# Graph layers on one core: 16 small numbers per group kept as bytes and loaded to registers four to a word

## The chip, the cores and the metric

The kernel runs on one core of a Trainium2 chip. A core has TensorE (PE: matmuls, with a separate track for weight loads, PEld), VectorE (DVE), ScalarE (ACT), GpSimd (POOL) and SyncE (SP), and 16 DMA engines. The metric is device time in microseconds, the median of the runs shown.

## The reference, cut to what matters

6250 nodes of 128 numbers, 206250 edges sorted by their target node. A first round of attention (8 heads of 16 channels) is added to x and normalised; a second round takes the mean of the neighbours, weighted by `edge_weight`, mixes it with x, and normalises again.

```python
hi = x[src] @ w1
hj = x[tgt] @ w2
e = leaky_relu(hi + hj, 0.3) * a
logits = e.reshape(-1, 8, 16).sum(-1)
seg_max = segment_max(logits, tgt, 6250)
exp = jnp.exp(logits - seg_max[tgt])
attn = exp / segment_sum(exp, tgt, 6250)[tgt]
x = _layernorm(x + segment_sum(hi.reshape(-1, 8, 16) * attn[:, :, None], tgt, 6250))
...
enhanced = segment_sum(x[src] * edge_weight[:, None], tgt, 6250)
counts = segment_sum(edge_weight, tgt, 6250)
x = _layernorm(x + mix(x, enhanced / counts))
```

## The kernel before

Nodes are cut into 49 tiles of 128, edges into 1612 tiles of 128. The edges are sorted by target, so one list of 1664 steps pairs each edge tile with the node tiles that it reaches; a step is one edge tile and one node tile. Sixteen steps (K) make a group, there are 104 groups, and buffers of rows and one-hot matrices form a ring of four groups. Each engine's program writes out the first four groups, then loops 25 times over a body of four groups (`groups`, L256 to L263), a lap; the last groups of a round are written out again.

Which node tile a step has is known only at run time. VectorE computes it in the preamble into one row on one partition, `node_tile_row`, 16-bit numbers (L842, L849). At the start of each group an engine loads the 16 numbers of the group from there into its registers with one TENSOR_LOAD, and uses each as an address: `node_tiles` at L536 for PE (which tile of `hj` is added at L556) and at L987 for DVE (which tile of `acc` a sum goes to, L1002 and L1023). In the second round PE loads 16 other numbers a group, the places of the edge tiles' rows in the ring (`places`, L651, from `place_row`, masked at L1179), and DVE the node tiles again.

Every engine works through its own list in order. The order in the attention round is written by hand:

- POOL gathers the source rows of each step by an indirect DMA (`gather`, L435 to L445, 16 a group). The gathers of group G wait until `idx_g` is ready, made by DVE three groups ahead, and until PE has summed the group that had the same buffers (L440).
- ACT makes the one-hot matrices S (L711, L715) and copies their transposes (L722).
- PE (`weave`, L609) transposes S (L531), adds the gathered row and the target's row in PSUM (L552 with the identity, L556 with the transposed one-hot), transposes logits and maxima (L568 to L593), and sums the messages of the group three back (L605).
- DVE (`weave`, L1025) begins a group with the last product of the group three back (L1012), then the register load (L988), the rescale of the first node tile (L1002, L1004), and the sixteen sums into `acc` (L1023), spread among the group's relu, reduction and addition (L908, L916, L924), the scans for the running maximum (L938 to L965) and the products (L1012).

A sum waits until the sum before the last is done, and PE's sums wait for DVE's to empty PSUM (L602). In the second round PE has only the sums (L672), DVE makes one-hots times weight (L1196) and adds (L1023), and POOL gathers as before. Between the rounds and at the end, `final` normalises (L1104 to L1176), with the part of POOL at L401.

Of the kernel before, what the change touches and what calls it, by code (L numbers as in the profile page):

```python
# [30 lines left out]
def graph_kernel(nc, x, src, dst, edge_weight, w1, w2, a, out):  # L31
    fp32, bf16, i32, i16 = mybir.dt.float32, mybir.dt.bfloat16, mybir.dt.int32, mybir.dt.int16
    ALU, ACT, AX = mybir.AluOpType, mybir.ActivationFunctionType, mybir.AxisListType
    ds = bass.ds
# [7 lines left out]
    ET, NT = -(-E // P), -(-N // P)  # L42
    K = 16
    NG = -(-(ET + NT - 1) // K)
    NS = NG * K
    SM = NS // P
    NA = NT + 1
    B, J = 4, K // 4
    RING = 4
# [34 lines left out]
    with ctx:  # L84
        def sb(name, shape, dt=fp32):
            return ctx.enter_context(nc.sbuf_tensor(name, shape, dt))
# [24 lines left out]
        node_tile_row = sb("node_tile_row", [1, NS + K], i16)  # L111
# [3 lines left out]
        src_idx = sb("src_idx", [P, NS + 3 * K], i16)  # L115
# [42 lines left out]
        flat_hj = hj[:, :, :].rearrange("p t w -> p (t w)")  # L158
# [3 lines left out]
        place_row = flat_hj[0:1, 3 * NS + 3 * K:3 * NS + 3 * K + NS // 2].bitcast(i16)  # L162
        step_row = flat_hj[0:1, 2 * NS:3 * NS]
# [4 lines left out]
        iota = flat_S[:, NS:2 * NS]  # L168
# [4 lines left out]
        edge_tile_row = weight[0:1, 0:NS]  # L173
        work = rows[:, :, :].rearrange("p k w -> p (k w)")[:, 0:2 * CT * C].rearrange("p (b t c) -> p b t c", b=2, t=CT)
# [19 lines left out]
        pre, w_ready = sems("pre w_ready")  # L194
# [8 lines left out]
        starts_made, through_made, node_tiles_ready = sems("starts_made through_made node_tiles_ready")  # L203
# [30 lines left out]
        def number(G):  # L234
            return G[0] * RING + G[1]
# [35 lines left out]
        def pair_tiles(n):  # L271
            return range(2 * n, min(2 * n + 2, NT))

# [184 lines left out]
        def _(pe):  # L458
# [75 lines left out]
            tile_of = [0] * K  # L534

            def node_tiles(G):  # L536

                _, values = nc.values_load_multi_w_load_instructions(
                    node_tile_row[0:1, ds(number(G) * K, K)], [mybir.EngineType.PE], min_val=0, max_val=NA - 1,
                    skip_runtime_bounds_check_because="a step's node tile is at most NT")  # L540
                tile_of[:] = values
# [107 lines left out]
            place_of = [0] * K  # L649

            def places(G):  # L651

                _, values = nc.values_load_multi_w_load_instructions(
                    place_row[0:1, ds(number(G) * K, K)], [mybir.EngineType.PE], min_val=0, max_val=RING * K - 1,
                    skip_runtime_bounds_check_because="a number modulo RING * K")
                place_of[:] = values
# [20 lines left out]
            pe.wait_ge(place_made, 1)  # L677
# [123 lines left out]
        def _(dve):  # L801
# [40 lines left out]
            dve.tensor_tensor(node_tile_row[:, 0:NS], iota[0:1, :], edge_tile_row, ALU.subtract).then_inc(pre, 1)  # L842
# [6 lines left out]
            dve.tensor_scalar(node_tile_row[:, 0:NS], node_tile_row[:, 0:NS], float(NT), None, ALU.min).then_inc(node_tiles_ready, 1)  # L849
# [135 lines left out]
            tile_of = [0] * K  # L985

            def node_tiles(G):  # L987
                _, values = nc.values_load_multi_w_load_instructions(  # L988
                    node_tile_row[0:1, ds(number(G) * K, K)], [mybir.EngineType.DVE], min_val=0, max_val=NA - 1,
                    skip_runtime_bounds_check_because="a step's node tile is at most NT")  # L990
                tile_of[:] = values
# [187 lines left out]
            dve.tensor_scalar(place_row[:, 0:NS], place_row[:, 0:NS], RING * K - 1, None, ALU.bitwise_and).then_inc(place_made, 1)  # L1179
            dve.memset(src_tile[:, NS:NS + 3 * K], 0).then_inc(src_turned, 1)  # L1180
# [73 lines left out]
```

## Time and profile before

| | us |
|---|---|
| median of 3 runs | 4502.3 |
| range of the runs | 4499.23 to 4504.96 |
| profiled execution, span | 4495.6 |
| in it: first gather of the attention round | 55.9 |
| last gather of the attention round | 2268.1 |
| first gather of the second round | 2375.5 |
| last gather of the second round | 4390.0 |

The span is the profiled execution's own time from the first to the last instruction; nothing is known of what lies around it, and it stands 6.7 us under the median. Times in rows are counted from the start of the span. In a timeline a number in brackets is the idle time before an instruction and what ended it; "issue" there means that the profile shows nothing that it waited for. An engine's name with a q is its sequencer, whose register operations and loads do not count as busy time.

### The profile page before, as it was taken

How to read it: one execution, taken by the hardware profiler on the slowest of the kernel's cores; microseconds unless marked ns; L12 is line 12 of the kernel's file. 1: busy time of each engine (PE TensorE's matmuls, PEld its weight loads, DVE VectorE, ACT ScalarE, POOL GpSimd, SP SyncE). 2: the span in 40 equal slices, each digit the busy share in tenths (PEclk: the TensorE clock that was granted, in tenths of full speed). 3: DMA queues.
4: the chain of work that ended last, by engine and by line, in shares of the span. 5: the costliest groups of instructions: out<-in, count | busy, mean ns of one | idle time of the engine just before them, and what ended most of it. 6: DMA issues, size and time to landing. Idle time of an engine off the chain costs nothing.

```text
span 4495.6 us, 71536 instructions
## 1 busy us (share of the span) xinstructions
PE 2689.0 (60%) x14510; PEld 2380.7 (53%) x14511; DVE 2542.5 (57%) x8967; ACT 1244.1 (28%) x3322; POOL 3243.1 (72%) x3332
## 2 busy tenths in 40 slices
PE   6778877878877777787753444444444444444442
PEld 5677767767766777676742333333333333333332
DVE  4667766766776776676774444444343444444437
ACT  4555555555555555555530000000000000000001
POOL 6777777777777777777757777777777777777771
PEclk8988888898898888988865555555555555555555
DMA  7222222222222222222212222222221122222221
GB/s 156 57 57 55 56 57 55 56 57 55 56 57 56 56 56 55 57 56 55 56 32 62 53 53 53 53 53 53 53 53 53 53 53 53 53 53 53 53 53 33
DMA packets 204536, 252.87 MB, mean 56 GB/s; under 512 B 103345, under 2 KB 150450, under 8 KB 204258
## 3 DMA queue, kind: packets, MB, share of 16 engines
q0 software_dynamic: 105664, 224.28, 20.6%
q1 hardware_dynamic: 98594, 26.20, 2.6%
q14 instruction: 263, 2.15, 0.1%
q8 instruction: 15, 0.25, 0.0%
HBM read 238.61 MB, written 14.02 MB: 56 GB/s over the span
## 4 chain that ended last, share of the span: by engine, by line
PE 41%; issue 18%; DMA 14%; POOL 11%; DVE 11%; DVEq 5%; ACT 1%; SPq 0%; POOLq 0%; ACTq 0%
DMA rows<-x_rows,idx_g 13%; PE psP L672 11%; POOL rows L443 11%; PE psP L605 9%; PE psU L552 7%; PE psU L556 6%; PE psT L531 4%; DVEq L988 4%; DVE weighted L908 2%; DVE rows L1012 2%; DVE acc L1023 1%; DVE logits L916 1%; DVE scan_b L965 1%; PE psC L593 1%; ACT x_sb L796 1%
## 5 line engine op out<-in xcount | busy, mean ns | idle before, releaser
L443 POOL DMA_INDIRECT rows<-hi_rows,idx_g x1664 | 1625.3, 977 | 588.1 <-issue 458.6
L443 POOL DMA_INDIRECT rows<-x_rows,idx_g x1612 | 1524.6, 946 | 498.4 <-issue 419.9
L672 PE MATMUL psP<-rows,S 128*128 x3328 | 866.2, 441 | 1242.0 <-DMA rows<-x_rows,idx_g 1066.4
L672 PEld LDWEIGHTS psP<-rows,S 128*128 128x128 f32 x3328 | 744.7, 328 | 1363.5 <-issue 1363.5
L1023 DVE TENSOR_TENSOR acc<-acc,psP 128x136 f32 (+1 forms) x3328 | 817.7, 283 | 770.6 <-PE psP L672 749.2
L1196 DVE TENSOR_SCALAR S<-neg_iota,neg_local_g,weight_g 128x128 f32<-128x128 f32 x1680 | 512.2, 351 | 380.4 <-PE psP L672 281.8
L605 PE MATMUL psP<-rows,S 128*128 128x136 f32 x3328 | 565.2, 315 | 207.5 <-DVE acc L1023 206.6
L711 ACT ACTIVATE S<-neg_iota,neg_local_g 128x128 f32<-128x128 f32 x1680 | 531.5, 386 | 343.7 <-DVE neg_local_g L885 335.9
L605 PEld LDWEIGHTS psP<-rows,S 128*128 128x128 f32 x3328 | 486.7, 214 | 255.8 <-DVE acc L1023 225.8
L791 ACT ACTIVATE rstd<-mv,eps_col 128x7 f32<-128x7 f32 x14 | 4.2, 300 | 2113.4 <-DVE mv L1168 2113.4
L556 PEld LDWEIGHTS psU<-hj,ST 128*128 128x128 f32 x3328 | 507.0, 212 | 42.0
L552 PE MATMUL psU<-rows,ident 128*128 128x272 f32 x1664 | 514.8, 437 | 0.0
L556 PE MATMUL psU<-hj,ST 128*128 x3328 | 510.1, 302 | 0.0
L531 PE MATMUL psT<-ident,S 128*128 128x128 f32 x1668 | 303.6, 312 | 268.2 <-issue 172.0
L531 PEld LDWEIGHTS psT<-ident,S 128*128 128x128 f32 x1668 | 223.2, 161 | 291.3 <-issue 281.4
L908 DVE SCALAR_TENSOR_TENSOR weighted<-psU,a_relu 128x512 f32<-128x512 f32 x416 | 284.6, 684 | 113.6 <-PE psU L556 100.1
L552 PEld LDWEIGHTS psU<-rows,ident 128*128 128x128 f32 x1664 | 324.8, 218 | 43.4
L1012 DVE TENSOR_TENSOR rows<-rows 128x512 f32<-128x512 f32 x416 | 282.5, 680 | 75.2 <-issue 75.2
L722 ACT ACTIVATE ST<-psT 128x512 f32<-128x512 f32 x417 | 244.0, 585 | 239.6 <-PE psT L531 216.3
L715 ACT ACTIVATE S<-S,one_col 128x512 f32<-128x512 f32 x420 | 303.2, 722 | 13.7
L916 DVE TENSOR_REDUCE logits<-weighted 128x32 f32<-128x512 f32 x416 | 278.2, 669 | 0.2
L1002 DVE TENSOR_TENSOR acc<-acc,rescale 128x256 f32 x104 | 45.0, 432 | 329.3 <-issue 329.3
(158 smaller groups left out, 1543.8 us busy)
## 6 DMA issues: line engine op xcount, KB each, us to landing
rows<-hi_rows,idx_g POOLq DMA_INDIRECT x1664
rows<-x_rows,idx_g POOLq DMA_INDIRECT x1612, 2.5
starts<-starts_flat SPq DMA_DIRECT2D x832, 8.0 KB
starts<-starts_flat SPq DMA_DIRECT2D x832, 0.1 KB
through<-through_flat SPq DMA_DIRECT2D x208, 0.5 KB
hi_rows<-rows SPq DMA_DIRECT2D x12, 272.0 KB, 4.1
x_rows<-x_sb SPq DMA_DIRECT2D x7, 448.0 KB, 3.0
out<-x_sb SPq DMA_DIRECT2D x6, 448.0 KB
```

Of the source, the lines that this page charges most:

```text
L443: pool.indirect_dma_start(rows[:, slot(G) + k, 0:width], None, table, bass.IndirectOffsetOnAxis(ap=idx_g[:, slot(G) // K, k:k + 1], axis=0)) \
L531: tr = pe.transpose(psT[:, k * P:k * P + P], S[:, slot(G) + j * B + k, :], ident[:, :])
L552: pe.matmul(U[:, 2 * i:2 * i + 2, 0:WX], ident[:, :], rows[:, s0 + 2 * i:s0 + 2 * i + 2, :], start=True, stop=True, skip_group_check=True)
L556: mm = pe.matmul(U[:, k, 0:WX], ST[:, j % 2, k * P:k * P + P], hj[:, ds(tile_of[j * B + k], 1), :], start=False, stop=True, skip_group_che ...
L605: mm = pe.matmul(psP[i][:, e * 256:e * 256 + WX], S[:, slot(Q) + k, :], rows[:, slot(Q) + k, :], start=True, stop=True)
L672: mm = pe.matmul(psP[i][:, e * 256:e * 256 + W1], S[:, slot(G) + k, :], rows[:, ds(place_of[k], 1), 0:W1], start=True, stop=True)
L711: op = act.activation(S[:, s0 + k, :], neg_iota[:, :], ACT.Square, scale=-1.0, bias=neg_local_g[:, parity(G), j * B + k:j * B + k + 1])
L908: dve.scalar_tensor_tensor(out=weighted[:, :].rearrange("p (k c) -> p k c", k=B), in0=psU[j % 2][:, :, 0:C], scalar=0.0, in1=a_relu[:, :]. ...
L916: dve.tensor_reduce(logits[:, slot(G) // K, :, j * B:j * B + B].rearrange("p h k -> p k h"), weighted[:, :].rearrange("p (k h c) -> p k h ...
L1012: dve.tensor_tensor(hi, hi, rows[:, s0:s0 + B, C:WX].rearrange("p k (h o) -> p k h o", o=1).to_broadcast([P, B, HEADS, CH]), ALU.mult).the ...
L1023: dve.tensor_tensor(at, at, psP[k // 2 % 2][:, k % 2 * 256:k % 2 * 256 + width], ALU.add).then_inc(done, 1)
L1196: op = dve.tensor_scalar(S[:, slot(G) + k, :], neg_iota[:, :], neg_local_g[:, parity(G), k:k + 1], weight_g[:, parity(G), k:k + 1], ALU.is ...
```

## The change

`node_tile_row` becomes a row of bytes. The subtraction of L842 writes 16-bit numbers into a row of `src_idx` that is not in use yet, and the minimum of L849 turns them into bytes. In the second round the masked `place_row` is also copied to bytes by DVE (`place_bytes`, a new instruction after L1179), and PE waits for that. The loads then fetch four 32-bit words and not 16 numbers, and `unpack` takes the bytes out of them with register operations: a mask for the first byte of a word, a shift and a mask for each of the other three. The number of loads stays the same.

```diff
-        node_tile_row = sb("node_tile_row", [1, NS + K], i16)
+        node_tile_row = sb("node_tile_row", [1, NS + K], u8)
...
+        WORD = 4
+
+        def unpack(words, top, why):
+
+            values = []
+            for w in words:
+                for b in range(WORD):
+                    part = (w >> (8 * b)) & 255 if b else w & 255
+                    values.append(nc.s_assert_within(part, 0, top, skip_runtime_bounds_check_because=why))
+            return values
...
             def node_tiles(G):
 
-                _, values = nc.values_load_multi_w_load_instructions(
-                    node_tile_row[0:1, ds(number(G) * K, K)], [mybir.EngineType.PE], min_val=0, max_val=NA - 1,
-                    skip_runtime_bounds_check_because="a step's node tile is at most NT")
-                tile_of[:] = values
+                _, words = nc.values_load_multi_w_load_instructions(
+                    node_tile_row.bitcast(i32)[0:1, ds(number(G) * (K // WORD), K // WORD)], [mybir.EngineType.PE],
+                    min_val=0, max_val=2 ** 30, skip_runtime_bounds_check_because="four node tiles of at most NT, a byte each")
+                tile_of[:] = unpack(words, NA - 1, "a step's node tile is at most NT")
...
-            pe.wait_ge(place_made, 1)
+            pe.wait_ge(place_made, 2)
...
-            dve.tensor_tensor(node_tile_row[:, 0:NS], iota[0:1, :], edge_tile_row, ALU.subtract).then_inc(pre, 1)
+            dve.tensor_tensor(node_tile_wide, iota[0:1, :], edge_tile_row, ALU.subtract).then_inc(pre, 1)
...
-            dve.tensor_scalar(node_tile_row[:, 0:NS], node_tile_row[:, 0:NS], float(NT), None, ALU.min).then_inc(node_tiles_ready, 1)
+            dve.tensor_scalar(node_tile_row[:, 0:NS], node_tile_wide, float(NT), None, ALU.min).then_inc(node_tiles_ready, 1)
...
             dve.tensor_scalar(place_row[:, 0:NS], place_row[:, 0:NS], RING * K - 1, None, ALU.bitwise_and).then_inc(place_made, 1)
+            dve.wait_ge(place_made, 1)
+            dve.tensor_copy(place_bytes, place_row[:, 0:NS]).then_inc(place_made, 1)
```

DVE's `node_tiles` and PE's `places` change in the same way. The register operations stand where a value is used, not at the load. On DVE, in the attention round's loop, from the load to the third of the sixteen sums, before (ISA is several register operations in one instruction, here those that make an address):

```order
L988 TENSOR_LOAD node_tile_row
L996 REGISTER_ALU
L1002 ISA
L1002 TENSOR_TENSOR acc<-acc,rescale 128x2x128
...
L1023 TENSOR_TENSOR acc<-acc,psP 128x136
L1023 ISA
L1023 TENSOR_TENSOR acc<-acc,psP 128x136
L1019 REGISTER_ALU
L1021 REGISTER_ALU
L1023 ISA
L1023 TENSOR_TENSOR acc<-acc,psP 128x136
```

and after the change (13 lines further down in the file):

```order
L1001 TENSOR_LOAD node_tile_row
L1009 REGISTER_ALU
L1011 REGISTER_ALU
L1015 REGISTER_ALU
L1015 ISA
L1015 TENSOR_TENSOR acc<-acc,rescale 128x2x128
...
L1036 TENSOR_TENSOR acc<-acc,psP 128x136
L1036 REGISTER_ALU x2
L1036 ISA
L1036 TENSOR_TENSOR acc<-acc,psP 128x136
L1032 REGISTER_ALU
L1034 REGISTER_ALU
L1036 REGISTER_ALU x2
L1036 ISA
L1036 TENSOR_TENSOR acc<-acc,psP 128x136
```

One mask stands ahead of the rescale (the first sum uses the same address), and a shift and a mask ahead of each further sum. On PE, in the same round, a step of four edge tiles from the identity matmuls on, before:

```order
L552 MATMUL psU<-rows,ident 128x2x136 x2
L556 ISA
L556 MATMUL psU<-hj,ST 128x136
L556 ISA
L556 MATMUL psU<-hj,ST 128x136
```

and after the change:

```order
L565 MATMUL psU<-rows,ident 128x2x136 x2
L569 REGISTER_ALU
L569 ISA
L569 MATMUL psU<-hj,ST 128x136
L569 REGISTER_ALU x2
L569 ISA
L569 MATMUL psU<-hj,ST 128x136
```

The same follows for the third and fourth edge tile of the step; ahead of the matmuls of the four steps there are 28 new register operations a group.

## Rows read from the trace of the kernel before

**Rows 1.** The page, part 1: busy time, share of the span, instructions.

```profile
PE 2689.0 (60%) x14510; PEld 2380.7 (53%) x14511; DVE 2542.5 (57%) x8967; ACT 1244.1 (28%) x3322; POOL 3243.1 (72%) x3332
```

**Rows 2.** Stretches: window, us, busy of each engine (instructions), PE clock, DMA share, GB/s.

```profile
160.80:2268.10 2107.30, 1674.44 (x10303) 1510.48 (x10304) 1471.68 (x4655) 1107.78 (x2973) 1548.10 (x1587) 0.87 0.25 56
...
2375.40:4390.00 2014.60, 837.03 (x3210) 719.85 (x3211) 823.07 (x3526) 0.00 (x0) 1523.65 (x1611) 0.50 0.20 53
```

**Rows 3.** The chain that ended last, from 1013 us: start, length, what.

```profile
1013.21 3.59 DVEq L988
...
1033.96 0.69 DVEq L988
...
1038.43 0.04 DVEq L1021
1038.47 0.04 issue
...
1044.56 0.93 PE psP L605 x8
...
1050.16 0.92 PE psU L552 x4
...
1052.05 0.69 DVE weighted L908
...
1054.54 0.69 DVEq L988
...
1095.60 2.90 issue
...
1098.74 3.59 DVEq L988
```

**Rows 4.** The page, part 5, POOL's gathers: busy, mean ns | idle before, releaser.

```profile
L443 POOL DMA_INDIRECT rows<-hi_rows,idx_g x1664 | 1625.3, 977 | 588.1 <-issue 458.6
```

**Rows 5.** POOL's waits from 50 to 2269 us: total us, times, longest.

```profile
POOL rows L443 <- PE psP L605: 129.6, 164, 4.2
```

**Rows 6.** POOL's timeline near 1020 us: start, length, engine, line, [idle before].

```profile
1021.37 0.94 POOL L443 DMA_INDIRECT rows<-hi_rows,idx_g  x1 [4.01 <-PE psP L605]
1022.62 0.94 POOL L443 DMA_INDIRECT rows<-hi_rows,idx_g  x1 [0.31 <-issue]
...
1032.72 1.31 POOL L443 DMA_INDIRECT rows<-hi_rows,idx_g  x1 [0.30 <-PE psP L605]
```

**Rows 7.** The register loads by line: times, ns min/median/max, first and last start.

```profile
L988 DVEq TENSOR_LOAD <-node_tile_row x208: 3583/3590/3824, 140.4 to 4423.2; - x104
...
L538 PEldq TENSOR_LOAD <-node_tile_row x104: 3783/3790/4227, 87.1 to 2263.0; - x104
```

**Rows 8.** DVE's timeline around a register load.

```profile
1032.53 0.68 DVE L1012 TENSOR_TENSOR rows<-rows 128x512 f32<-128x512 f32 x1
1033.13 0.68 DVE L916 TENSOR_REDUCE logits<-weighted 128x32 f32<-128x512 f32 x1
...
1037.78 0.42 DVE L1002 TENSOR_TENSOR acc<-acc,rescale 128x256 f32 x1 [3.13 <-issue]
```

**Rows 9.** PE's timeline in the same group.

```profile
1034.77 0.63 PE L531 MATMUL psT<-ident,S 128*128 128x128 f32 x4 [2.41 <-issue]
...
1039.07 2.18 PE L605 MATMUL psP<-rows,S 128*128 128x136 f32 x8 [0.72 <-DVE acc L1023]
```

**Rows 10.** The end of the attention round: timelines of POOL and of DVE.

```profile
2268.10 0.94 POOL L443 DMA_INDIRECT rows<-hi_rows,idx_g  x1 [0.30 <-issue]
...
2284.32 0.69 DVE L908 SCALAR_TENSOR_TENSOR weighted<-psU,a_relu 128x512 f32<-128x512 f32 x1 [0.45 <-PE psU L556]
...
2290.73 1.19 DVE L1002 TENSOR_TENSOR acc<-acc,rescale 128x256 f32 x1 [2.64 <-issue]
```

**Rows 11.** The gathers by line, last row: from issue to landing.

```profile
DMA to landing us min/median/max: 2.4/2.5/3.5
```

**Rows 12.** DVE's timeline in the preamble.

```profile
36.63 1.88 DVE L842 TENSOR_TENSOR node_tile_row<-S,weight 1x1664 int16<-1x1664 f32 x1
...
38.80 0.57 DVE L849 TENSOR_SCALAR node_tile_row<-node_tile_row 1x1664 int16<-1x1664 int16 x1
...
43.06 0.23 DVE L861 CAST weighted<-S 128x128 f32<-128x128 int32 x1 [2.90 <-DMA S<-edge_rows,edge_tile_col]
```

**Rows 13.** DVE's timeline behind the last gather.

```profile
4402.57 0.60 DVE L1196 TENSOR_SCALAR S<-neg_iota,neg_local_g,weight_g 128x128 f32<-128x128 f32 x2 [3.59 <-PE psP L672]
```

More of the change, by code:

```diff
@@ L31, in graph_kernel @@
 def graph_kernel(nc, x, src, dst, edge_weight, w1, w2, a, out):
-    fp32, bf16, i32, i16 = mybir.dt.float32, mybir.dt.bfloat16, mybir.dt.int32, mybir.dt.int16
+    fp32, bf16, i32, i16, u8 = mybir.dt.float32, mybir.dt.bfloat16, mybir.dt.int32, mybir.dt.int16, mybir.dt.uint8
     ALU, ACT, AX = mybir.AluOpType, mybir.ActivationFunctionType, mybir.AxisListType
@@ L162, in graph_kernel @@
         place_row = flat_hj[0:1, 3 * NS + 3 * K:3 * NS + 3 * K + NS // 2].bitcast(i16)
+        place_bytes = flat_hj[0:1, 3 * NS + 3 * K + NS // 2:3 * NS + 3 * K + NS // 2 + NS // 4].bitcast(u8)
         step_row = flat_hj[0:1, 2 * NS:3 * NS]
@@ L173, in graph_kernel @@
         edge_tile_row = weight[0:1, 0:NS]
+        node_tile_wide = src_idx[0:1, 0:NS]
         work = rows[:, :, :].rearrange("p k w -> p (k w)")[:, 0:2 * CT * C].rearrange("p (b t c) -> p b t c", b=2, t=CT)
@@ L651, in places @@
             def places(G):
[L653 to L656, printed above, removed]
+                _, words = nc.values_load_multi_w_load_instructions(
+                    place_bytes.bitcast(i32)[0:1, ds(number(G) * (K // WORD), K // WORD)], [mybir.EngineType.PE],
+                    min_val=0, max_val=2 ** 30, skip_runtime_bounds_check_because="four numbers modulo RING * K, a byte each")
+                place_of[:] = unpack(words, RING * K - 1, "a number modulo RING * K")
             def sums1(G):
@@ L987, in node_tiles @@
             def node_tiles(G):
[L988 to L991, printed above, removed]
+                _, words = nc.values_load_multi_w_load_instructions(
+                    node_tile_row.bitcast(i32)[0:1, ds(number(G) * (K // WORD), K // WORD)], [mybir.EngineType.DVE],
+                    min_val=0, max_val=2 ** 30, skip_runtime_bounds_check_because="four node tiles of at most NT, a byte each")
+                tile_of[:] = unpack(words, NA - 1, "a step's node tile is at most NT")
             def scale_first(Q):
```

## The prediction

> **What bounds the kernel now.** I read the page's head first [rows 1]: POOL is busiest (72%), PE 60%, DVE 57%; no engine is full, so the shares name no bound. The stretches tell more [rows 2]. From 160.8 to 2268.1 us (the attention round) PE, DVE and POOL are each at 70 to 80%; from 2375.4 to 4390.0 us (the second round) POOL runs 1611 gathers in 2014.6 us while PE and DVE are under half busy. There every gather follows the last after 0.94 + 0.30 us, one per 1.25 us: POOL alone sets this stretch, and what DVE and PE save in it moves nothing.
>
> In the attention round the chain of work that ended last [rows 3] does not pass through POOL. It repeats, per group of 16 steps: DVE's register load (3.59 us at 1013.21, the next at 1033.96), DVE's rescale and first two sums, PE's sums at 1039.07 [rows 9], PE's transposes and matmuls to 1052.05, DVE's last relu, scan, product and reduction, and the load after that at 1054.54: 20.58 us from the one before. Every fourth group adds about 3 us at DVE's loop branch (2.90 us of "issue" from 1095.60), so a lap of four groups, load at 1013.21 to load at 1098.74, is 85.5 us, or 21.4 a group. POOL's own pace here [rows 4 to 6]: 1625.3 us busy for 1664 gathers, 458.6 us of idle time under "issue", and 164 idle times put down to PE, 129.6 us together, of which 164 x 0.30 = 49 us is the usual gap between two gathers. The rest, 80 us, is true waiting (4.01 us before the gather at 1021.37, about one such wait a lap). Its work is therefore 1625.3 + 458.6 + 49 = 2133 us, or 20.5 us a group. So DVE and PE bound this round, but POOL stands only 0.9 us a group behind. That caps the gain, whatever the loads give back.
>
> **The loads.** A TENSOR_LOAD of 16 values takes 3.59 us on DVE and 3.79 us on PE [rows 7]; each engine has 104 of them in either round. Now it fetches four words. No row shows a load of four: in proportion it is 0.90 us, if all of it is fixed 3.59. I take 1.2 us, near the proportional end, because the time of 16 hardly varies (3583 to 3590 ns, minimum to median, on DVE) while the traffic around it does, which looks like 16 equal steps and a small start. Saving: 2.4 us a load. On DVE the engine stands idle for most of it (3.13 us before the rescale; the rest is the product issued just ahead) [rows 8], and the chain holds all of it. On PE the sequencer has run ahead, so only 2.41 of 3.79 us is idle [rows 9]; a load of 1.2 us vanishes under the matmuls.
> The Trainium skill (Runtime: NRT & Kernel Launch, Instruction fetch mechanics) puts a register load at about 200 ns a register; sixteen make 3.2 us, near the 3.59 us measured, and four make 0.8 us, by which DVE's group would be 0.4 us shorter still and the total the same.
>
> **The shifts and masks.** Each engine gets 28 single register operations a group: one for the first byte of a word, two for the others. They are not made at the load but ahead of each use. On DVE one takes 0.04 us and 0.04 us passes to the next [rows 3], so some 0.085 us each and 2.4 us if none is hidden; I take PE's to be the same. Where do they stand? Between the load and the second sum, on the chain, there are three (0.26 us). The next four of that cluster lie under DVE's wait for PE. The others stand among sums that alternate with reductions and products of 0.68 us: the sequencer spends some 0.9 us on two sums with their added operations and one large operation, the data path about 1.0. So most are hidden; I take 0.3 us exposed in all, bounds 0.2 and 2.4. On PE the added ones stand behind the identity matmuls of a step (0.92 us [rows 3]), for which the sequencer has already run ahead: zero, and up to 2.4 us if the cover is gone. DVE's group is then 20.58 - 2.4 + 0.3 = 18.5 us, with its share of the branch 19.3, below POOL's 20.5. PE also loses its two gaps (2.41 and 0.72 us) and perhaps some of the slow stretch after them (its sums at 1039.07 take 2.18 us [rows 9], those at 1044.56 in the chain 0.93). **POOL becomes the bound.** It sits a ring of buffers ahead, so the 3 us branch no longer reaches it.
>
> **The sum, against the profiled 4495.6 us:**
> - POOL's waits go: of 80 us some 3 stay in the filling of the ring: -77.
> - Today DVE ends far behind POOL: last gather issued at 2268.10, last relu at 2284.32 [rows 10], 16.2 us. With POOL as the bound it is the landing (2.5 us [rows 11]), the matmuls (1.89 from 1050.16 to the relu [rows 3]) and a little for slow ones, 5 us: -11.
> - Draining the round takes three more loads on DVE, with idle times of 2.64 us and less [rows 10]: -6.8, and +3.7 for half of 84 exposed operations: -3.
> - New on DVE ahead of the final stage: a copy of 1664 numbers to bytes on one partition, between 0.57 us (like the minimum in place) and 1.88 us (like the subtraction) [rows 12]: +1.2. The minimum that now writes bytes (0.57 us, at most 1.88) hides in the 2.90 us that DVE then waits for the first table [rows 12].
> - Second round: nothing up to the last gather at 4390.04. Behind it DVE still has three groups, each with 3.59 us of idle time for the load [rows 13]; 3 x 2.4 less, and sums and one-hots there are short, so two thirds of 84 operations show: -2.
> Together -92: 4403.5 us in a profiled execution. The runs shown have a median 6.7 us over the profiled span, so **4410 us**, 2.0% faster. The largest unknown of this case is how often a gather is held up by DVE (below): 0 to 1 us a group instead of 0.5, that is -50 or +50 us. Its own range is 4372 to 4462.
>
> **Rivals.**
> 1. DVE and PE stay the bound, only less so. Break-even with POOL is a net saving of 0.9 us a group out of my 2.1. A load of four at 2.2 us with 1 us of operations exposed saves 0.4: half of the 75 us of waits goes and the lag stays, about 4460 (4440 to 4493). For it: nothing shows the load of four, and a PE that now waits for gathers may run at the lower clock (0.50 granted in the second round [rows 2]). Against it: both must miss. 0.18.
> 2. **Slower**: the shifts and masks cost what the load saves, and more. DVE's sequencer works in order, and a sum waits for the sum before the last, so it can't always run ahead. Fully exposed they are 28 x 0.085 = 2.4 us a group, and this turns slower as soon as the load of four takes over 1.2 us; with a fixed load of 3.59 us it is +2.4 x 104 = 250 us, 4750; with 2.4 us of load +125, 4625. Against it: the chain goes through PE for 13 of 20.6 us, and what DVE does beside that is off it. 0.08.
> 3. POOL slows down. A gather that starts 0.19 us after DVE's product of two SBUF operands began takes 1.31 us and not 0.94 [rows 6, 8]; today this befalls one or two of a group's four products. With POOL as the bound DVE's phase locks to the gathers; if all four meet one at 0.37 us, a group costs 1.5 us in place of 0.5: +104 on the sum, 4514, just slower. The Trainium skill (SBUF — State Buffer, Who interferes with whom) says that a DVE instruction with two SBUF inputs contends with a GpSimd instruction that reads SBUF; the trace agrees, with 0.37 us. 0.06.
> 4. The load is a fixed cost and the operations are hidden: the same within 0.2%, 4500. 0.04.
> The forecast has 0.64.
>
> **How the numbers follow.** A measurement can tell about 0.2% (9 us) from no change. Faster by more: the forecast, rival 1 and a third of rival 3, 0.84. Same: rival 4 and a third of 3, 0.06. Slower: rival 2 and the last third of 3, 0.10. The range goes from the forecast's lower end, 4372, to 4475, which takes in its upper end and the nearer half of rival 1.
>
> **What would show it.** Right: TENSOR_LOAD near 1.2 us on both engines; POOL's waits for PE in the attention round down to the 0.30 us gap, gathers back to back, the last one issued near 2191 us; DVE's or PE's idle time there put down to gathers; about 5 us from the last gather to the last relu; the second round's 2014.6 us unchanged. Wrong: loads over 2.2 us; a 4 us wait once a lap still on POOL; sums further apart, with the sequencer named between them; more gathers of 1.3 us.

## The result, and the profile after

| | before | after |
|---|---|---|
| median, us | 4503.6 (4 runs) | 4399.3 (4 runs, 4396.5 to 4402.5) |
| ratio | | 0.9771, 95% interval 0.9757 to 0.9785 |
| profiled execution, span, us | 4495.6 | 4400.7 |

Predicted were 4410 us, with a range from 4372 to 4475. The span fell by 94.9 us where the sum said 92, so some 3 of the 10.7 us between forecast and median lie in the sum. The rest is the allowance: 6.7 us were added for what lies between a span and a median, but the kernel after has its median 1.4 us below its profiled span. There are only 1.8 us around that span (4402.5 against 4400.7), and the other executions were shorter.

The page of the kernel after, parts 1 and 2 (the clock row), and its gathers of the attention round from part 5. The lines named here stand 13 further down in the file than before (L1194, the copy, is new; what follows it stands 15 further down).

```profile
PE 2557.9 (58%) x14510; PEld 2224.3 (51%) x14511; DVE 2655.2 (60%) x8968; ACT 1240.6 (28%) x3322; POOL 3235.5 (74%) x3332
...
PEclk8999999999999999999955555555555555555555
...
L456 POOL DMA_INDIRECT rows<-hi_rows,idx_g x1664 | 1616.1, 971 | 511.3 <-issue 493.8
```

Against [rows 1] PE is 131 us less busy with the same instructions, and POOL, the bound of both rounds now, holds its 3235 us in a shorter span. DVE is 113 us busier with one instruction more. 94 us of it are the sums L1036 (911.9 us busy, 817.7 before): register operations stand between them now, and two sums in a row overlap less.

The waits of the kernel after from 50 to 2269 us (total, times, longest), the two of POOL and the largest of PE and DVE:

```profile
POOL rows L456 <- issue: 493.8, 1619, 0.3
PE psU L565 <- DMA rows<-hi_rows,idx_g: 369.6, 292, 1.9
...
DVE weighted L921 <- PE psU L569: 320.2, 252, 10.5
...
POOL rows L456 <- PE psP L618: 17.5, 45, 4.1
```

POOL's waits for PE were 129.6 us in 164 times [rows 5]. Now they are 17.5 in 45, and 44 of them are the usual gap of 0.30 us: one true wait of 4.1 us is left, in the filling of the ring (before the gather at 140.9 us). In its place PE waits 369.6 us for gathers to land, a wait that the kernel before did not have among its large ones. The chain that ended last shows the same; here it is from 1028 us, in the middle of the attention round (start, length, what):

```profile
1028.81 0.94 POOL rows L456
...
1030.06 0.94 POOL rows L456
1031.00 0.30 issue
1031.31 0.94 POOL rows L456
1032.25 0.30 issue
```

In [rows 3] the chain passed through DVE's load, DVE's sums and PE's matmuls; here gather follows gather, one per 1.25 us.

The register loads by line (times, ns min/median/max, first and last start), DVE's and PE's of the node tiles:

```profile
L1001 DVEq TENSOR_LOAD <-node_tile_row x208: 340/344/599, 141.7 to 4329.4; - x104
...
L551 PEldq TENSOR_LOAD <-node_tile_row x104: 327/332/971, 87.9 to 2166.1; - x104
```

A load of four words takes 0.34 us where [rows 7] had 3.59 and 3.79 for sixteen numbers, and where the prediction put 1.2.

The gathers by line (the same columns) give the stretches:

```profile
L456 POOL DMA_INDIRECT rows<-hi_rows,idx_g x1664: 940/944/1994, 56.1 to 2182.3; - x185
L456 POOL DMA_INDIRECT rows<-x_rows,idx_g x1612: 940/944/1026, 2281.9 to 4297.8; - x180
```

DVE's timeline of the kernel after: the last relu of the attention round, the rescale behind it, and the end of the draining (the merge of the sums, L1122, belongs to `final`):

```profile
2187.82 0.69 DVE L921 SCALAR_TENSOR_TENSOR weighted<-psU,a_relu 128x512 f32<-128x512 f32 x1 [1.98 <-PE psU L569]
...
2191.51 3.90 DVE L1015 TENSOR_TENSOR acc<-acc,rescale 128x256 f32 x1
...
2228.37 0.57 DVE L1192 TENSOR_SCALAR hj<-hj 1x1664 int16<-1x1664 int16 x1
2228.98 2.79 DVE L1194 CAST hj<-hj 1x1664 uint8<-1x1664 int16 x1
...
2231.75 2.37 DVE L1122 TENSOR_TENSOR acc<-acc 128x392 f32<-128x392 f32 x1
```

With [rows 10] and the table before, the difference of the two spans divides so:

| stretch | before, us | after, us | predicted | measured |
|---|---|---|---|---|
| start to first gather | 55.9 | 56.1 | 0 | +0.2 |
| gathers of the attention round | 2212.2 | 2126.2 | -77 | -86.0 |
| last gather to last relu | 16.2 | 5.5 | -11 | -10.7 |
| last relu to first gather of the second round | 91.1 | 94.1 | -3 + 1.2 | +3.0 |
| gathers of the second round | 2014.6 | 2015.9 | 0 | +1.3 |
| last gather to end | 105.6 | 102.9 | -2 | -2.7 |

The mechanism is the one forecast. The largest term came out 9 us better, and one small term has the other sign.

### The profile page after: what moved, and what is told of

Read it like the earlier page. It is cut to its first block, busy times and chain, and to the rows that moved or that the text cites. A ratio compares the mean times of both kernels' runs of the same rounds, so it can differ in the third digit from the quotient of the medians.

```text
span 4400.7 us, 83185 instructions
## 1 busy us (share of the span) xinstructions
PE 2557.9 (58%) x14510; PEld 2224.3 (51%) x14511; DVE 2655.2 (60%) x8968; ACT 1240.6 (28%) x3322; POOL 3235.5 (74%) x3332
## 4 chain that ended last, share of the span: by engine, by line
POOL 51%; issue 30%; PE 7%; DVE 5%; DMA 4%; DVEq 1%; ACT 1%; POOLq 1%; SPq 0%; ACTq 0%
POOL rows L456 51%; DMA rows<-x_rows,idx_g 3%; PE psP L685 3%; PE psP L618 2%; DMA rows<-hi_rows,idx_g 1%; PE psU L565 1%; PE psU L569 1%; DVE acc L1036 1%; ACT x_sb L809 1%; DVE rows L1025 0%; DVE weighted L921 0%; DVE x_sb L1168 0%; DVE logits L929 0%; POOLq L453 0%; DVEq L1036 0%
## 5 line engine op out<-in xcount | busy, mean ns | idle before, releaser
L456 POOL DMA_INDIRECT rows<-hi_rows,idx_g x1664 | 1616.1, 971 | 511.3 <-issue 493.8
L1036 DVE TENSOR_TENSOR acc<-acc,psP 128x136 f32 (+1 forms) x3328 | 911.9, 287 | 1051.6 <-PE psP L685 956.3
L685 PEld LDWEIGHTS psP<-rows,S 128*128 128x128 f32 x3328 | 746.3, 329 | 1363.8 <-issue 1363.4
L565 PE MATMUL psU<-rows,ident 128*128 128x272 f32 x1664 | 495.2, 421 | 391.8 <-DMA rows<-hi_rows,idx_g 369.6
L618 PE MATMUL psP<-rows,S 128*128 128x136 f32 x3328 | 516.5, 296 | 101.5 <-DVE acc L1036 96.9
L565 PEld LDWEIGHTS psU<-rows,ident 128*128 128x128 f32 x1664 | 292.9, 196 | 501.6 <-DMA rows<-hi_rows,idx_g 302.2
L618 PEld LDWEIGHTS psP<-rows,S 128*128 128x128 f32 x3328 | 448.8, 199 | 132.3 <-DVE acc L1036 111.5
L569 PEld LDWEIGHTS psU<-hj,ST 128*128 128x128 f32 x3328 | 452.8, 192 | 33.9
L569 PE MATMUL psU<-hj,ST 128*128 x3328 | 457.8, 281 | 0.0
L544 PE MATMUL psT<-ident,S 128*128 128x128 f32 x1668 | 269.5, 286 | 16.8 <-ACT S L728 13.5
L544 PEld LDWEIGHTS psT<-ident,S 128*128 128x128 f32 x1668 | 201.9, 147 | 21.9 <-issue 14.8
L749 ACT ACTIVATE last_max<-psC 1x128 f32<-1x128 f32 x104 | 27.7, 266 | 340.1 <-PE psC L587 340.1
```

The source lines that it names most:

```text
L456: pool.indirect_dma_start(rows[:, slot(G) + k, 0:width], None, table, bass.IndirectOffsetOnAxis(ap=idx_g[:, slot(G) // K, k:k + 1], axis=0)) \
L544: tr = pe.transpose(psT[:, k * P:k * P + P], S[:, slot(G) + j * B + k, :], ident[:, :])
L565: pe.matmul(U[:, 2 * i:2 * i + 2, 0:WX], ident[:, :], rows[:, s0 + 2 * i:s0 + 2 * i + 2, :], start=True, stop=True, skip_group_check=True)
L569: mm = pe.matmul(U[:, k, 0:WX], ST[:, j % 2, k * P:k * P + P], hj[:, ds(tile_of[j * B + k], 1), :], start=False, stop=True, skip_group_che ...
L618: mm = pe.matmul(psP[i][:, e * 256:e * 256 + WX], S[:, slot(Q) + k, :], rows[:, slot(Q) + k, :], start=True, stop=True)
L685: mm = pe.matmul(psP[i][:, e * 256:e * 256 + W1], S[:, slot(G) + k, :], rows[:, ds(place_of[k], 1), 0:W1], start=True, stop=True)
```

## Experiments

Three questions were open: what the load of four words is cheap for, what the shifts and masks cost, and whether POOL truly is the bound after and DVE with PE before.

### One engine alone

In the attention round DVE's loads packed and PE's left at 16 numbers of 16 bits, from a second row; then PE's packed and DVE's left, in both rounds. PE's places of the second round, with their copy, stay packed in both. Both rows stand on partition 64 of a shared tile, to find room.

```diff
+            dve.tensor_scalar(node_tile_half[:, 0:NS], node_tile_wide, float(NT), None, ALU.min).then_inc(node_tiles_ready, 1)
...
-                _, words = nc.values_load_multi_w_load_instructions(
-                    node_tile_row.bitcast(i32)[0:1, ds(number(G) * (K // WORD), K // WORD)], [mybir.EngineType.PE],
...
+                _, values = nc.values_load_multi_w_load_instructions(
+                    node_tile_half[0:1, ds(number(G) * K, K)], [mybir.EngineType.PE], min_val=0, max_val=NA - 1,
```

> DVE alone loads packed bytes (four words) and takes them apart; PE loads its 16 node tiles of the attention round as 16-bit numbers as before (both rows are kept). Theory: DVE's load was the one on the chain and PE's 2.4 us gap off it, so the attention round becomes bound by POOL here too: nearly all of the gain, 4398 to 4415 us, POOL's true waits for PE under 10 us, DVE's load 0.34 us, PE's still 3.79 us. Rival (PE's stall was the one that mattered, by the lower clock behind it): 4450 to 4500 us, with POOL still waiting once a lap.

> PE alone loads packed bytes; DVE loads 16 16-bit numbers as before. Theory: DVE's 3.59 us load stays on the chain, so the gain is small: 4490 to 4505 us, laps of about 85 us, POOL's true waits near 75 us. Rival (PE's stall mattered): 4400 to 4450 us.

With DVE alone packed: 4398.5 us (4394.3 to 4400.4), ratio 0.9783 (0.9766 to 0.9799), the whole gain of the change. With PE alone packed: 4508.3 us, ratio 1.0030 (1.0020 to 1.0039), no gain and 12 us lost, 3 us beyond the upper end of what was expected. By the gathers of its profile (2214.0 us in the attention round, 110.5 to the second, 2017.4 in it, 108.3 to the end) only 1.8 us of that lie in the attention round; 3.2 lie ahead of the second, where the copy is. POOL's waits for PE over the attention round, DVE packed and then PE packed:

```profile
POOL rows L467 <- PE psP L629: 14.3, 47, 0.3
```

```profile
POOL rows L467 <- PE psP L629: 111.0, 69, 4.1
```

DVE's load was on the path, and PE's 3.79 us vanish under its matmuls even where POOL is the bound: with DVE packed POOL's longest wait is the gap. With PE alone packed POOL keeps some 90 us of true waits (111.0 less 69 gaps of 0.30). Packing PE's numbers does nothing for the time.

### Width or count

Two numbers to a word, eight words, the rows still of 16 bits; then sixteen words, each number kept in 32 bits, nothing packed, no shifts and masks at all (the rows stand on partition 64 here too). Both edits are shown against the changed kernel.

```diff
-                    part = (w >> (8 * b)) & 255 if b else w & 255
+                    part = (w >> 16) & 65535 if b else w & 65535
```

```diff
-        node_tile_row = sb("node_tile_row", [1, NS + K], u8)
+        node_tile_row = misc[64:65, 0:NS + K].bitcast(i32)
...
-                    node_tile_row.bitcast(i32)[0:1, ds(number(G) * (K // WORD), K // WORD)], [mybir.EngineType.DVE],
+                    node_tile_row[0:1, ds(number(G) * K, K)], [mybir.EngineType.DVE], min_val=0, max_val=NA - 1,
```

> The rows stay 16-bit, two numbers to a word: eight words a load on both engines, one mask or one shift and mask a value, no bytes and no extra copy. It gives the load of eight. Theory A (a load of 32-bit words is cheap and 16-bit numbers are read one by one at 0.22 us): load under 0.6 us. Theory B (each value past a few costs, on the line through 4 at 0.34 and 16 at 3.59 us, 0.27 us each): 1.4 us. The time by either: POOL stays the bound, 4392 to 4405 us.

> The rows are 32-bit numbers: sixteen words a load, nothing packed, no shifts, masks or bytes (the row lies on another partition for room). Theory A (the type costs, not the number of values): load under 1 us, and with no added register operations and no copy 4385 to 4398 us. Theory B (the number of values costs): load about 3.6 us and the time of before, 4495 to 4510 us.

Eight words: 4398.6 us (4396.6 to 4400.0), ratio 0.9781 (0.9765 to 0.9798). Sixteen words: 4386.5 us (4383.9 to 4389.5), ratio 0.9756 (0.9740 to 0.9772). DVE's loads, eight words and then sixteen:

```profile
L997 DVEq TENSOR_LOAD <-node_tile_row x208: 591/598/855, 136.4 to 4325.4; - x104
```

```profile
L998 DVEq TENSOR_LOAD <-misc x208: 1093/1101/1351, 137.1 to 4313.5; - x104
```

4, 8 and 16 words take 0.344, 0.598 and 1.101 us, which is 0.063 us a word and 0.09 once. Sixteen numbers of 16 bits take 3.59 us, 0.224 us each if nothing of it is fixed (no other number of them was loaded). The partition is not the reason: from partition 64 DVE's load of sixteen 16-bit numbers takes the same, here in the kernel with PE alone packed.

```profile
L1014 DVEq TENSOR_LOAD <-misc x208: 3583/3590/3821, 135.4 to 4432.9; - x104
```

So sixteen registers as such did not cost 3.59 us: the width of what was loaded into them did. Rows of 32-bit numbers bring 2.49 of the 3.25 us that the change takes from a load, without one register operation to take numbers apart, and since POOL bounds the round, all of the time.

### The register operations alone

The loads of before, each node tile kept in both bytes of its number, and 28 shifts and masks a group on PE and on DVE to take it out.

```diff
-                tile_of[:] = values
+                tile_of[:] = [nc.s_assert_within((v >> 8) & 255 if i % 4 else v & 255, 0, NA - 1, skip_runtime_bounds_check_because="a node tile")
+                              for i, v in enumerate(values)]
...
-            dve.tensor_scalar(node_tile_row[:, 0:NS], node_tile_row[:, 0:NS], float(NT), None, ALU.min).then_inc(node_tiles_ready, 1)
+            dve.tensor_scalar(node_tile_row[:, 0:NS], node_tile_row[:, 0:NS], float(NT), 257.0, ALU.min, ALU.mult).then_inc(node_tiles_ready, 1)
```

> The kernel before with its loads untouched (16 numbers of 16 bits each), but with the register operations of the change added: each node tile is kept in both bytes of its 16-bit number, and on PE and on DVE 28 shifts and masks a group take it out again, ahead of the same matmuls and sums as in the change. My theory: most of them lie beside work, and about three of them (0.26 us) a group stand on the chain between the load and the second sum; 104 groups give about +27 us (+10 to +50) on the kernel before, with the loads still at 3.59 and 3.79 us. Rival: they are exposed in full on DVE, 28 x 0.085 = 2.4 us a group, which is +250 us. Second rival: hidden in full, 0.

4512.3 us (4510.5 to 4514.7), ratio 1.0026 (1.0016 to 1.0036): 12 us more than before, at the lower end of what was expected. The gathers of the attention round:

```profile
L443 POOL DMA_INDIRECT rows<-hi_rows,idx_g x1664: 938/944/2686, 55.3 to 2277.2; - x185
```

They take 2221.9 us, 9.7 more than before or 0.09 us a group; full exposure (250 us) is out. The 0.09 is rough: by the ratio's interval the kernel loses 7 to 16 us in all, and two executions of one kernel can differ by 9 us over this round (last experiment). Most of the rest stands behind the last gather.

### Who is the bound

The same three kernels (before, changed, sixteen words) with fewer gathers: in the attention round POOL fetches the rows of three steps of four, and the fourth step's rows are left out (POOL sets their buffers to zero once, in the preamble).

```diff
-                        for k in range(j * B, j * B + B):
+                        for k in range(j * B, j * B + B - (rnd == 0)):
...
-                pe.wait_ge(rows_in[slot(G) // K][j], (lap(G) + 1) * (16 * B))
+                pe.wait_ge(rows_in[slot(G) // K][j], (lap(G) + 1) * (16 * (B - 1)))
```

> The kernel before, with one part left out: in the attention round POOL gathers the rows of only three of every four steps (the fourth step's rows are not fetched, so its numbers are not those of the reference), and all else stays. POOL's floor falls from 20.5 to 15.5 us a group. My theory: DVE and PE bound the attention round of the kernel before, so it gains only what POOL's held gathers and lags still cost: the attention round within 15 us of before, the whole within -30 to +5 us. Rival (POOL is bound there already): -5 x 104 = -520 us.

> The changed kernel with the same part left out: three of every four steps' rows are gathered in the attention round. My theory: POOL bounds the attention round after the change, so the time falls until DVE and PE bound it again at their own pace with the short load: 18.4 to 19.3 us a group with the loop branch, against 20.4: -120 to -210 us on the changed kernel, some 4190 to 4280 us. Rival (the change only moved PE and DVE to POOL's pace by chance, and they could go no faster): within 20 us of the changed kernel.

> The kernel with 16 numbers of 32 bits loaded (1.10 us, nothing packed, no shifts and masks), with the same part left out: three of every four steps' rows are gathered in the attention round. With POOL out of the way it shows what the shifts and masks cost on the chain of DVE and PE, against a load that is 0.76 us longer: with 0.26 us a group of them exposed it is 0.5 us a group slower than the changed kernel with the same part left out, +50 us; with 0.76 us exposed the same; with 2.4 us exposed 1.6 us a group faster, -170 us.

Before with fewer gathers: 4504.2 us, ratio 1.0007 (0.9996 to 1.0017), no change. Changed kernel with fewer gathers: 4156.0 us, ratio 0.9231 to before, 243 us less than with all gathers and more than the 120 to 210 expected. Sixteen words: 4150.6 us, ratio 0.9219. The gathers of before and of the changed kernel, each with fewer:

```profile
L444 POOL DMA_INDIRECT rows<-hi_rows,idx_g x1248: 938/944/2627, 57.0 to 2271.2; - x179
```

```profile
L457 POOL DMA_INDIRECT rows<-hi_rows,idx_g x1248: 938/944/2876, 57.8 to 1927.7; - x179
```

In the kernel before, a quarter of POOL's work can go and the round takes 2214.2 us in place of 2212.2; POOL's waits for PE grow from 129.6 to 608.9 us. DVE and PE were the bound, whole. After the change the same cut shortens the round from 2126.2 to 1869.9 us. This is DVE's and PE's own pace with the short load: 18.0 us a group with the loop branch in it (1869.9 over 104), where 18.4 to 19.3 were expected, against 21.3 before (2214.2 over 104). They stand 2.4 us a group ahead of POOL's 20.4, so the change has used 0.9 of the 3.3 us that it freed.

The third kernel has the same pace, 1869.3 us (58.1 to 1927.4), with a load 0.76 us longer and no register operations. So the step of 3.3 us a group only happens to equal the 3.25 us of the changed kernel's load: here the load gives back 2.49 us and the step is the same. Some 0.8 us a group comes from elsewhere. PE is the engine that changed beside it. Its busy time and granted clock (last but two) over the round, for the changed kernel and for sixteen words with fewer gathers:

```profile
160.80:1930.00 1769.20, 1534.41 (x10296) 1372.13 (x10296) 1491.35 (x4655) 1095.10 (x2970) 1245.44 (x1187) 0.95 0.24 51
```

```profile
160.80:1930.00 1769.20, 1495.49 (x10296) 1354.17 (x10296) 1462.84 (x4648) 1095.01 (x2970) 1242.48 (x1186) 0.97 0.24 51
```

Before, the same work had 1674 us and a clock of 0.87 [rows 2]. The runs do not show how much of these 140 to 180 us lies on the chain.

If the load stands wholly on the path, the operations of the changed kernel, with the slightly lower clock beside them, cost 0.76 us a group here, some eight times what they cost beside the long load. DVE's timeline of the changed kernel, with all gathers, shows some of it (the first sums behind a load):

```profile
1026.42 0.43 DVE L1015 TENSOR_TENSOR acc<-acc,rescale 128x256 f32 x1
...
1027.15 0.61 DVE L1036 TENSOR_TENSOR acc<-acc,psP 128x136 f32 x2
1027.93 0.68 DVE L1036 TENSOR_TENSOR acc<-acc,psP 128x136 f32 x2 [0.17 <-DVE acc L1036]
```

Two sums take 0.61 and 0.68 us where others of the same group take 0.46 to 0.50. Why the operations cost less beside the long load was not tried further.

### The copy, and the two best kernels side by side

The changed kernel with the places of the second round left as 16-bit numbers; the changed kernel again; the sixteen words again.

```diff
-                    place_bytes.bitcast(i32)[0:1, ds(number(G) * (K // WORD), K // WORD)], [mybir.EngineType.PE],
+                    place_row[0:1, ds(number(G) * K, K)], [mybir.EngineType.PE], min_val=0, max_val=RING * K - 1,
...
-            dve.tensor_copy(place_bytes, place_row[:, 0:NS]).then_inc(place_made, 1)
```

> The changed kernel with one part undone: the places of the second round are again loaded by PE as 16 numbers of 16 bits, so DVE's copy of them to bytes ahead of the final stage (2.79 us) goes, and PE has no shifts and masks in the second round; the node tiles stay packed. My theory: the copy stood on the path, and behind the last gather PE's operations cost less than its long load would: the stretch from the last relu to the second round's first gather falls by about 2.8 us, the stretch behind the last gather stays within 2 us or grows by what PE's load shows there (3.8 us at most for the last groups), the second round's gathers keep 2014 to 2016 us: -4 to +4 us on the changed kernel. Rival (the copy is hidden): the stretch ahead of the second round unchanged.

> The changed kernel again, on the same chip as the next one and the one before, as their standard. Expected 4394 to 4402 us.

> The kernel with 16 numbers of 32 bits a load, nothing packed, against the changed kernel on the same chip. My theory: it is 10 to 15 us faster, of which by the stretches about 4 us lie ahead of the second round (no copy), 5 to 6 us behind the last gather (no shifts and masks between short sums), and the rest in the attention round. Rival (the 12 us of the first comparison were the chip's): within 5 us.

Medians of five: 4398.1 us (4394.5 to 4400.7), 4393.4 (4389.8 to 4397.0) and 4391.9 (4390.7 to 4394.4); ratios to before 0.9779, 0.9770 and 0.9765. The 13 us between the first two medians (4399.3 and 4386.5) shrank to 1.4 and the intervals of the ratios overlap. The 10 to 15 us expected of the sixteen words did not come; the rival, within 5 us, did. The changed kernel came out just under what was expected of it, and the kernel with 16-bit places stands 4.7 us above it, where -4 to +4 were expected. The gathers of the two best kernels, changed kernel first, show one thing in which they differ:

```profile
L456 POOL DMA_INDIRECT rows<-hi_rows,idx_g x1664: 940/944/2331, 56.1 to 2173.3; - x185
L456 POOL DMA_INDIRECT rows<-x_rows,idx_g x1612: 940/944/1030, 2272.0 to 4285.2; - x180
```

```profile
L453 POOL DMA_INDIRECT rows<-hi_rows,idx_g x1664: 941/947/2054, 55.9 to 2179.2; - x185
L453 POOL DMA_INDIRECT rows<-x_rows,idx_g x1612: 941/947/1052, 2275.1 to 4292.8; - x180
```

In this execution of the sixteen words, and in that with the 16-bit places, a gather takes 947 ns at the median, and in all others 944, whatever the kernel. 3 ns on 3276 gathers are 9.8 us; of the shift between the medians it is a part only, since the changed kernel also became faster, with the same 944 ns. The stretches, from the same rows of each profile:

| us | attention gathers | to the second round | its gathers | to the end | gather, ns |
|---|---|---|---|---|---|
| changed kernel | 2126.2 | 99.6 | 2015.9 | 102.9 | 944 |
| changed kernel again | 2117.2 | 98.7 | 2013.2 | 102.8 | 944 |
| with 16-bit places | 2116.3 | 94.3 | 2019.0 | 107.1 | 947 |
| sixteen words | 2120.6 | 95.6 | 2013.7 | 97.1 | 944 |
| sixteen words again | 2123.3 | 95.9 | 2017.7 | 97.6 | 947 |

Outside the gathers the sixteen words are 8 to 10 us shorter, both times: 3 to 4 ahead of the second round and 5 to 6 behind the last gather. One group there takes DVE 10.7 us in the changed kernel (4308.17 to 4318.91), 9.55 with sixteen words (4296.04 to 4305.59), 12.0 before (4402.57 to 4414.57). What the gathers take is 944 or 947 ns each, and the same kernel with the same 944 ns still differs by 9 us in the attention round (2126.2 and 2117.2), of which 5 are gathers held up by DVE (1616.1 us busy and 1611.0) and 4 the one true wait, which the second execution does not have. A kernel with sixteen words is therefore at least as fast as the change, as far as the medians tell, and simpler; that it is 8 us faster is read from its stretches and not settled by the medians.

The copy: without it the way to the second round is 4.4 and 5.3 us shorter than in the two runs of the changed kernel, more than its own 2.79 us and the 2.8 expected. DVE's timeline without the copy:

```profile
2215.90 0.57 DVE L1192 TENSOR_SCALAR hj<-hj 1x1664 int16<-1x1664 int16 x1
...
2216.45 0.50 DVE L1122 TENSOR_TENSOR acc<-acc 128x392 f32<-128x392 f32 x1
2216.99 2.13 DVE L1124 TENSOR_SCALAR acc<-acc 128x392 f32<-128x392 f32 x1
...
2221.79 2.09 DVE L1149 TENSOR_TENSOR rows<-acc 128x896 f32<-128x896 f32 x2
```

and with it, in the second execution of the changed kernel:

```profile
2221.81 2.37 DVE L1122 TENSOR_TENSOR acc<-acc 128x392 f32<-128x392 f32 x1
2224.21 0.37 DVE L1124 TENSOR_SCALAR acc<-acc 128x392 f32<-128x392 f32 x1
```

The addition L1122 takes 0.50 us and not 2.37, but the next instruction 2.13 and not 0.37: the copy moves the long time from one to the other, and the pair takes 2.63 us without it and 2.74 with it. From the mask L1192 to the products L1149 it is 5.89 us without the copy and 8.82 with it (2218.43 to 2227.25), so the copy costs 2.93. The rest of the 4.4 and 5.3 us lies ahead of the mask: from the last relu to it are 38.0 us without the copy, and 40.6 and 39.3 in the two executions of the changed kernel. Behind the last gather PE's long loads show again, 107.1 against 102.8 us, 4.3 where at most 3.8 were expected. So the short loads of the places earn back what the copy costs; that they earn more is not settled by one profile each.

## Why the prediction was right, and which of its steps missed

**The bound before.** "DVE and PE bound this round" and "POOL stands only 0.9 us a group behind" held: a quarter fewer gathers changed nothing before, and the round ended at POOL's pace once the load was short.

**The load** was mis-sized: 1.2 us predicted, 0.34 measured, outside the bounds of 0.90 to 3.59. The failed step is "in proportion it is 0.90 us". It took sixteen registers as the unit, but the change also changes the width of what is loaded, and a 32-bit word costs 0.063 us where a 16-bit number costs 0.224. The Trainium skill (Runtime: NRT & Kernel Launch, Instruction fetch mechanics) has about 200 ns a register; the 16-bit loads agree with 0.224 us, the 32-bit words do not, with 0.063 us. The error hardly reached the total, because POOL's pace caps the gain from a net saving of 0.9 us a group on: 2.1 or 3.3 give the same. That a load mis-sized by more than three times cost nothing is owed to this cap, not to the estimate of the load.

**The shifts and masks.** 0.3 us a group exposed was predicted; 0.09 measured beside the long load and 0.76 where POOL is out of the way. The one lies just under the bounds of 0.2 to 2.4, the other within them, and in the attention round both are hidden behind the gathers. Rival 2, slower through these operations, is out: beside the long load, where it had +250 us, they cost 12.

**POOL's waits** (-77 predicted, -86.0 measured). True waiting fell to 4 us, where 3 were said. The other 9 us are gathers that DVE holds up: POOL's busy time was taken as unchanged at 1625.3 us and is 1616.1, and 1664 times 0.944 us are 1570.8, so 45 us of hold-ups where there were 54. In the second profile of the changed kernel they are 40 (1611.0 busy). 44 of the 45 us stand on the 513 gathers that overlap a product or a rescale of DVE, both of two SBUF operands. The 0.5 us a group that the prediction allowed for them was well sized (45 us over 104 groups are 0.43), though its own 50 us below 4410 give 4360 and not the 4372 of its range. Rival 3, in which all of a group's products meet a gather, is out for this kernel, though the hold-ups remain: two gathers of 1.11 and 1.12 us stand at 1024.71 and 1026.13.

**The lag of DVE behind the gathers** (-11 predicted, -10.7 measured): 5.5 us from the last gather to the last relu, 5 predicted.

**Draining and copy** (-3 and +1.2 predicted, +3.0 measured). Two steps failed. First, the copy takes 2.79 us, beyond its upper bound of 1.88, and costs 2.93: from the mask to the first products behind it are 8.82 us (2228.37 to 2237.19), and before 5.89:

```profile
2325.18 0.57 DVE L1179 TENSOR_SCALAR hj<-hj 1x1664 int16<-1x1664 int16 x1
...
2331.07 2.09 DVE L1136 TENSOR_TENSOR rows<-acc 128x896 f32<-128x896 f32 x2
```

Second, "three more loads on DVE, with idle times of 2.64 us and less" counted the first of them as free to take away. It was not. POOL's timeline at that place, before and after:

```profile
2287.62 4.00 POOL L422 TENSOR_TENSOR hj<-hj 1x1664 f32<-1x1664 f32 x1
```

```profile
2191.12 4.00 POOL L435 TENSOR_TENSOR hj<-hj 1x1664 f32<-1x1664 f32 x1
```

POOL's subtraction ends at 2291.62 before and at 2195.12 after. DVE's rescale, of two SBUF operands, ends 0.30 us later in both: it starts at 2290.73 and takes 1.19 us [rows 10], and starts at 2191.51 and takes 3.90. With sixteen words it is the same (4.00 us from 2185.69, and the rescale from 2186.44 to 2189.99). The rescale waits for POOL's instruction to end, and the 2.6 us saved at the load went there. The Trainium skill (SBUF — State Buffer, Who interferes with whom) says that such a DVE instruction contends with a GpSimd instruction that reads SBUF, that the port pair which they share is an exclusive lock, and that the order of issue decides who is blocked; the trace agrees, with 3.90 us for what takes 0.42 elsewhere. The sign stood in [rows 10]: 1.19 us where [rows 8] have 0.42 for the same line. From the last relu to the mask the changed kernel needs 40.6 us (39.3 in its second execution) and before 40.9, not 3 us less. Behind the first rescale the two other loads had left DVE idle for 2.09 and 2.33 us, and the way from there to the mask is only 0.3 us shorter; so the new operations and what comes with them took about 4 us, where the prediction had 3.7.

**The second round and its end** (0 and -2 predicted, +1.3 and -2.7 measured) held, the second through two errors that cancel: the loads save 3.25 us each and not 2.4, and the operations cost more, 10.7 us a group against 9.55 with sixteen words, although their load is 0.76 us longer, so 1.9 us of 2.4 exposed, where two thirds (1.6) were taken.

**Rivals 1 and 4** are out with the load at 0.34 us. What spoke for rival 1, a PE that waits for gathers at a lower clock, did not come: the granted clock rose, to 0.98 over the attention round.

## What to carry to other kernels

Look at what bounds a stretch and at how far behind the next engine stands: that cap (0.9 us a group) set the time here, and neither the load's price nor that of the operations moved it. Before packing small numbers to save register loads, keep them in 32 bits and load them as they are; here this gave all of the gain without an instruction more, for a row of twice the size of the 16-bit one. Where a saved wait stands ahead of an instruction that takes longer than its like elsewhere, look at what the other engines do in that moment, since the saving may only lengthen it.

## What the hardware showed that was not expected

- A TENSOR_LOAD from SBUF costs 0.063 us for each 32-bit word and 0.09 once on DVE (0.344, 0.598, 1.101 us for 4, 8, 16), 0.064 and 0.07 on PE (0.332, 0.591, 1.104), and 0.224 us for each 16-bit number on DVE (3.59 for 16; 3.79 on PE), if nothing of it is fixed.
- A DVE instruction with two SBUF operands that starts within a 4.00 us TENSOR_TENSOR of POOL ended 0.30 us after it in three kernels, with 1.19, 3.90 and 3.55 us for 0.42.
- A copy of 1664 numbers from 16 bits to bytes on one partition takes 2.79 us while POOL merges sums (5.16 us for two from 2228.53), and the minimum L862 that writes as many bytes in the preamble 1.01. Whether the copy too waits for POOL was not tried.
- PE's granted clock over the attention round rose from 0.87 [rows 2] to 0.98 (160.8 to 2182.3 us), so its rows stand at the higher of its two levels (2.4 GHz) nearly throughout, with PE waiting for gathers in short pieces (1.9 us at most). Most of the rise came with DVE's load and not with PE's own: it is 0.95 with DVE alone packed, where PE still stands idle for its load (169.5 us under "issue" ahead of L555), and 0.90 with PE alone packed. The second round stays at 0.50, the lower level of 1.2 GHz.

```profile
160.80:2182.28 2021.48, 1544.76 (x10347) 1358.23 (x10348) 1513.69 (x4678) 1109.65 (x2990) 1538.40 (x1585) 0.98 0.27 59
```

- At the median a gather takes 944 ns in eleven profiles and 947 in two, one of these of a kernel (sixteen words) that had 944 in its other profile; on 3276 gathers that is 10 us, as much as the difference between two versions. What sets it stays open.
